# Cross attentions: v as 32-column weights, four heads side by side in PSUM, turned back once a batch

**Profiler page.** The page is one execution under the profiler, slowest core; times in us unless marked ns, Lnnn a source line. Parts: engine busy times, 40 slices in busy tenths (PEclk is TensorE's granted clock), DMA queues, the critical chain, the costliest instruction groups (busy, mean ns, idle before and its releaser), DMA issues. The chain is left out here.

```text
span 2230.1 us, 34135 instructions
## 1 busy us (share of the span) xinstructions
PE 1722.9 (77%) x12269; PEld 1580.9 (71%) x12269; DVE 1560.5 (70%) x2378; ACT 1253.1 (56%) x2388; POOL 805.6 (36%) x427
## 2 busy tenths in 40 slices
PE   5465756655669997999999978996898954999980
PEld 2355545545669996889999976885888844999980
DVE  3998989989956665447767565665767654767756
ACT  4577766756535554447888633332544424888860
POOL 2988887787610000140000143442333344000005
PEclk8786868777789998999999998997999966999995
DMA  5001000001010002035666338001000016665623
GB/s 178 29 30 38 30 29 29 30 30 37 10 38 11 9 5 83 20 107 194 216 222 208 115 101 295 0 0 40 11 10 9 0 47 227 219 223 205 219 96 106
DMA packets 91799, 195.54 MB, mean 88 GB/s; under 512 B 16848, under 2 KB 66640, under 8 KB 80016
## 3 DMA queue, kind: packets, MB, share of 16 engines
q1 hardware_dynamic: 73952, 165.86, 21.7%
q0 software_dynamic: 6144, 16.79, 2.3%
q10 hardware_dynamic: 11568, 11.14, 1.5%
HBM read 150.37 MB, written 43.38 MB: 87 GB/s over the span
## 5 line engine op out<-in xcount | busy, mean ns | idle before, releaser
L87 PE MATMUL e_u<-e_xnt_lo,e_w_hi 128*128 128x256 f32 (+1 forms) x800 | 255.5, 319 | 32.9 <-DVE e_w_lo L2188 14.7
L384 PE MATMUL m_ps_t<-ident,m_h 128*128 128x128 f32 x512 | 102.5, 366 | 219.3 <-DVE m_h L686 189.2
L88 PE MATMUL e_a<-e_w_hi,e_hid_lo 128*128 128x256 f32 x928 | 262.8, 283 | 0.0
L87 PE MATMUL e_a<-e_w_lo,e_hid_hi 128*128 128x256 f32 x928 | 262.7, 283 | 0.0
L89 PE MATMUL e_a<-e_w_hi,e_hid_hi 128*128 128x256 f32 x928 | 262.6, 283 | 0.0
L384 PEld LDWEIGHTS m_ps_t<-ident,m_h 128*128 128x128 f32 x512 | 81.4, 188 | 232.8 <-DVE m_h L686 201.6
L88 PE MATMUL e_u<-e_xnt_hi,e_w_lo 128*128 128x256 f32 (+1 forms) x800 | 242.7, 303 | 0.0
L89 PE MATMUL e_u<-e_xnt_hi,e_w_hi 128*128 128x256 f32 (+1 forms) x800 | 242.2, 303 | 0.0
L671 DVE RECIPROCAL m_quot<-m_quot 128x512 f32<-128x512 f32 x64 | 212.8, 3331 | 27.6 <-POOL m_quot L266 27.3
L1738 DVE TENSOR_TENSOR e_hid_lo<-e_hid,e_hid_hi 128x256 fp32r<-128x256 f32 (+1 forms) x216 | 108.7, 504 | 172.9 <-ACT e_hid_hi L1554 170.7
L1547 ACT ACTIVATE e_hid<-e_u,e_b 128x256 f32<-128x256 f32 (+1 forms) x216 | 115.8, 536 | 138.6 <-PE e_u L89 136.6
(11 more groups left out here) (388 smaller groups left out, 4886.2 us busy)
## 6 DMA issues: line engine op xcount, KB each, us to landing
e_raw<-in_e_W SPq DMA_DIRECT2D x90, 1024.0 KB, 4.8
m_b_all<-m_rows SPq DMA_DIRECT2D x32, 512.0 KB, 3.6
regions<-zeros SPq DMA_DIRECT2D x1, 16384.0 KB, 53.3
sorted_out<-e_block_out ACTq DMA_DIRECT2D x42, 256.0 KB, 2.2
e_block_in<-regions SPq DMA_DIRECT2D x23, 256.0 KB, 3.3
e_b<-in_e_b SPq DMA_DIRECT2D x45, 128.0 KB, 5.0
sorted_in<-zeros SPq DMA_DIRECT2D x1, 4864.0 KB, 18.4
e_block_in<-sorted_in SPq DMA_DIRECT2D x19, 256.0 KB, 5.4
```

The source lines that it names most:

```text
L87: nc.tensor.matmul(out, lh, rl, start=first, stop=False, skip_group_check=skip)
L88: nc.tensor.matmul(out, ll, rh, start=False, stop=False, skip_group_check=skip)
L384: last = nc.tensor.transpose(ps_t[:, b // 2, left:left + P], h[:, at, k, c, b * P:(b + 1) * P], ident[:])
```

**Old kernel.**

| | before |
|---|---|
| median of 3 runs | 2234.47 us |
| profiled execution, its own time | 2231.94 us |
| profiled execution, span | 2230.1 us |
| granted TensorE clock, mean | 0.887 |
| busy: PE / PEld / DVE / ACT / POOL | 1722.9 / 1580.9 / 1560.5 / 1253.1 / 805.6 us |
| first and last product with v | 653.7 us, 1790.7 us |

**Computes.**

```python
q = split_heads(Q @ Wq.T + bq)          # 16 heads of 16 features
k = split_heads(K @ Wk.T + bk)
v = split_heads(V @ Wv.T + bv)
scores = einsum('bhqd,bhkd->bhqk', q, k) / sqrt(16)
probs = softmax(scores, axis=-1)        # the second one: scores + mask first
out = einsum('bhqk,bhkd->bhqd', probs, v)
x = x + out.transpose(0, 2, 1, 3).reshape(B, S, D) @ Wo.T + bo
```

**Patch.** The operands of the product with v change places. v, padded to 32 columns a head (16 features and 16 ones), is the weights, and the turned exponentials move. The results of four heads lie side by side in PSUM partitions (32 each), with queries along the columns, four slots of a batch in one bank. Once a batch ScalarE copies the bank to `heads_t`, TensorE turns it back by four transposes into a new bank `ps_h`, and VectorE divides from there, in two multiplications instead of one. The turned exponentials have one PSUM bank instead of two. Later work of a batch is placed two steps later, and the hardware loop has two rounds instead of three, with more steps unrolled.

```diff
@@ -769,16 +769,16 @@
     HEADS, HD = 16, DM // 16
     SIDES = P // HD
     ROWS = SIDES // 2
-    VW = HD + 1
+    VW = 2 * HD
     NEG = -1e9
     SLOTS = BATCH * ROWS
     UB = 2
     UT, US, UNITS = UB * SEQ, UB * ROWS, BATCH // UB
 
-    TURN, USE, SCALE, HEADS_TURN, PROJECT, ADD = 2, 3, 7, 8, 9, 11
+    TURN, USE, GATHER, BACK, SCALE, HEADS_TURN, PROJECT, ADD = 2, 3, 7, 8, 9, 10, 11, 13
     BODY = 2 * US
     HEAD = ADD
-    LOOPS = (SLOTS - HEAD) // BODY
+    LOOPS = (SLOTS - ROWS - 1 - HEAD) // BODY
 
     with ExitStack() as ctx:
         def sb(n, shape, dt=F32):
@@ -813,17 +813,18 @@
         top = sb("top", [P, ROWS, 4])
         masked_s = sb("masked_s", [P, 2, 4, SEQ]) if masked else None
         probs_t = sb("probs_t", [P, 2, 4 * SEQ])
-        inv_sum = sb("inv_sum", [P, HEADS])
+        heads_t = sb("heads_t", [P, ROWS, SEQ])
+        inv_sum = sb("inv_sum", [P, ROWS, 4])
         mixed = sb("mixed", [P, DM])
         mixed_t = (sb("mixed_hi", [P, KT, SEQ], F32R), sb("mixed_lo", [P, KT, SEQ], F32R))
 
-        ps_s, ps_t, ps_f = ([ps(f"{n}{i}") for i in range(2)] for n in ("s", "t", "f"))
-        ps_o, ps_p = ps("o"), ps("p")
+        ps_s, ps_f = ([ps(f"{n}{i}") for i in range(2)] for n in ("s", "f"))
+        ps_t, ps_o, ps_h, ps_p = ps("t"), ps("o"), ps("h"), ps("p")
 
         names = ("w_loaded w_high w_low side_set variance_ready scale_ready cn_loaded cn_turned cn_high "
                  "cn_low k_ready k_taken v_ready v_taken xn_ready bias_added xn_turned xn_high xn_low q_ready q_scaled "
                  "q_even q_odd scores_ready scores_taken scores_masked shift_ready probs_ready probs_turned "
-                 "probs_copied heads_ready mixed_ready mixed_turned mixed_high mixed_low out_ready x_updated "
+                 "probs_copied heads_ready heads_copied heads_back mixed_ready mixed_turned mixed_high mixed_low out_ready x_updated "
                  "ones_set mask_ready chain")
         s = core.stage_sems(name + "_", names)
         LOADS = 9 + 2 * masked
@@ -907,6 +908,7 @@
                 pe.sem_inc(s["cn_turned"], 1)
                 pe.sem_inc(s["probs_turned"], ROWS)
                 pe.sem_inc(s["heads_ready"], 2)
+                pe.sem_inc(s["heads_back"], 1)
                 pe.sem_inc(s["mixed_turned"], 1)
                 pe.sem_inc(s["out_ready"], 1)
                 pe.wait_ge(s["ones_set"], 1)
@@ -976,9 +978,9 @@
                     if there:
 
                         pe.wait_ge(s["probs_ready"], n + 1)
-                        pe.wait_ge(s["probs_copied"], n + 1)
+                        pe.wait_ge(s["probs_copied"], n + 2)
                         for j in range(4):
-                            last = nc.tensor.transpose(ps_t[c % 2][:, j * SEQ:(j + 1) * SEQ],
+                            last = nc.tensor.transpose(ps_t[:, j * SEQ:(j + 1) * SEQ],
                                                        shifted[:, (c - TURN) % ROWS, j, :], ident[:])
                         last.then_inc(s["probs_turned"], 1)
                     n, t, b, there = at(k, c, USE)
@@ -989,13 +991,22 @@
                         if (c - USE) % US == 0:
                             pe.wait_ge(s["v_taken"], t + 1)
                         if r == 0:
-                            pe.wait_ge(s["mixed_ready"], b + 1)
+                            pe.wait_ge(s["heads_copied"], b + 1)
                         for j in range(4):
                             head = SIDES * (j // 2) + 2 * r + j % 2
-                            last = nc.tensor.matmul(ps_o[:, head * VW:(head + 1) * VW],
+                            last = nc.tensor.matmul(ps_o[j * VW:(j + 1) * VW, r * SEQ:(r + 1) * SEQ],
+                                                    v[:, i, (c - USE) // ROWS % UB, head, :],
                                                     probs_t[:, (c - USE) % 2, j * SEQ:(j + 1) * SEQ],
-                                                    v[:, i, (c - USE) // ROWS % UB, head, :], start=True, stop=True)
+                                                    start=True, stop=True)
                         last.then_inc(s["heads_ready"], 1)
+                    if ends(c, BACK):
+
+                        b = at(k, c, BACK)[2]
+                        pe.wait_ge(s["heads_copied"], 1 + b + 1)
+                        pe.wait_ge(s["mixed_ready"], b + 1)
+                        for r in range(ROWS):
+                            last = nc.tensor.transpose(ps_h[:, r * P:(r + 1) * P], heads_t[:, r, :], ident[:])
+                        last.then_inc(s["heads_back"], 1)
                     if ends(c, HEADS_TURN):
 
                         b = at(k, c, HEADS_TURN)[2]
@@ -1028,6 +1039,7 @@
                 for i, (t, (hi, lo)) in enumerate(zip(raw, split)):
                     nc.scalar.activation(hi[:], t[:], ACT.Copy).then_inc(s["w_high"], 1)
                 ac.sem_inc(s["probs_copied"], 2)
+                ac.sem_inc(s["heads_copied"], 1)
                 nc.scalar.preload_act_table(ACT.Exp)
                 ac.wait_ge(s["side_set"], 1)
 
@@ -1063,12 +1075,18 @@
                     even_heads(t, 0, range(ROWS))
 
                 def step(k, c):
+                    if ends(c, GATHER):
+                        b = at(k, c, GATHER)[2]
+                        ac.wait_ge(s["heads_ready"], 2 + ROWS * b + ROWS)
+                        ac.wait_ge(s["heads_back"], b + 1)
+                        nc.scalar.activation(heads_t[:].rearrange("p r t -> p (r t)"), ps_o[:],
+                                             ACT.Copy).then_inc(s["heads_copied"], 1)
                     n, _, _, there = at(k, c, TURN)
                     if there:
 
                         ac.wait_ge(s["probs_turned"], ROWS + n + 1)
                         ac.wait_ge(s["heads_ready"], n + 1)
-                        nc.scalar.activation(probs_t[:, c % 2, :], ps_t[c % 2][:],
+                        nc.scalar.activation(probs_t[:, c % 2, :], ps_t[:],
                                              ACT.Copy).then_inc(s["probs_copied"], 1)
                     n, t, _, there = at(k, c, 0)
                     if there:
@@ -1171,13 +1189,16 @@
                     if ends(c, SCALE):
 
                         e = at(k, c, SCALE)[2]
-                        dve.wait_ge(s["heads_ready"], 2 + ROWS * e + ROWS)
+                        dve.wait_ge(s["heads_back"], 1 + e + 1)
                         dve.wait_ge(s["mixed_turned"], e + 1)
-                        heads = ps_o[:, 0:HEADS * VW].rearrange("p (h d) -> p h d", d=VW)
-                        link(nc.vector.reciprocal(inv_sum[:], heads[:, :, HD]))
-                        nc.vector.tensor_tensor(mixed[:].rearrange("p (h d) -> p h d", d=HD), heads[:, :, 0:HD],
-                                                inv_sum[:].unsqueeze(2).to_broadcast([P, HEADS, HD]),
-                                                ALU.mult).then_inc(s["mixed_ready"], 1)
+                        heads = ps_h[:].rearrange("p (r j d) -> p r j d", j=ROWS, d=VW)
+                        link(nc.vector.reciprocal(inv_sum[:], heads[:, :, :, HD]))
+                        for m in range(KT):
+                            last = nc.vector.tensor_tensor(
+                                mixed[:, m * P:(m + 1) * P].rearrange("p (r o d) -> p r o d", o=2, d=HD),
+                                heads[:, :, 2 * m:2 * m + 2, 0:HD],
+                                inv_sum[:, :, 2 * m:2 * m + 2].unsqueeze(3).to_broadcast([P, ROWS, 2, HD]), ALU.mult)
+                        last.then_inc(s["mixed_ready"], 1)
                     if there:
                         r = c % ROWS
                         scores = ps_s[c % 2][:].rearrange("p (j t) -> p j t", t=SEQ)
```

**Predicted.** The prediction took TensorE's stream to bound both cross attentions. From 2234 us, -41 for the product with v, +16 for turning back and +4 for the tails gave 2213, say 2214 us, range 2186 to 2262.

**Effect.** The kernel now needs 1.2% less time.

The changed kernel takes 2207.07 us (median of 4 runs, 2204.21 to 2210.47), against 2234.47 us before. The ratio is 0.9882, with a 95% interval of 0.9864 to 0.9900: about 27 us, 1.2%, faster.

What follows compares the result with a forecast made beforehand.

Steps and rivals of the forecast that it cites:

- What bounds the stages: In both cross attentions TensorE sets the pace, busy for 183.0 of 196 us and 172.3 of 190 us.
- The main cause: In the product with v, four heads in four partition quarters run side by side, arithmetic 0.22 us a slot.
- The product's term: Product with v: a slot goes from 0.82 to 0.5 us, 0.32 us less in each of 128 slots, -41 us.
- The turning back: Four added transposes a batch on TensorE, 0.43 us and some latency: 0.5 x 32 = +16 us.
- The longer tail: The tail of each cross attention stage is two steps longer: about +4 us together.
- The waits do not cancel: TensorE's 20.8 us wait for scaled heads passes to ScalarE's copy; this and one buffer less were taken to cancel.
- One bank less for the turned exponentials: ScalarE's copy of transposed probabilities and the next transposes wait on each other more; no size of its own.
- The way to slower: Products with v don't overlap or mode changes eat the saving: kernel near 2264 us; slower by over 0.2%, chance 0.31.

**Why the prediction was right, and which of its terms were off.**

The prediction was 2214 us with a range of 2186 to 2262; the kernel took 2207.07 us. Direction and reason were right, and two terms were mis-sized in opposite ways: the product with its borders gained 17 us more than forecast, and waits and other passes cost some 10 us more. That the time came out within 7 us of the forecast is in part luck.

**What bounds the stages.** The prediction held that TensorE's stream sets the pace of both cross attentions. It does: the groups of that stream and its idle time, taken from the two traces, sum to -28.2 us; the two stages are 28.4 us shorter and the span 27.7 us. With the four transposes of the turning back done twice, the first stage grew by 6.9 us for 7.0 us of added passes.

**The main cause.** The four heads' products with v run at the same time in four quarters of 32 partitions. The eight passes of a slot went from 0.82 to 0.35 us, 113.6 to 46.8 us over both stages. With the same 32-column weights, but all four products of a slot put in one quarter, the product took 127.2 us and the kernel 2257.25 us, slower than the 2237.64 us of the kernel before beside it. Two quarters gave 73.0 us and 2216.80 us. The shorter weight load (107 to 110 ns a record for 192) was there in all three; without the overlap the change of places is a loss.

The Trainium skill, TensorEngine Tiling (Array Packing), Key Properties, says that tiles operate independently and can load and multiply in parallel; the trace agrees, with four passes started 7 ns apart and the eight of a slot done in 0.35 us, where one quarter takes 0.99 us.

**The product's term was too small.** The prediction took 0.5 us for a slot's product with the changes of mode, -0.32 us in each of 128 slots, -41 us. Measured are -66.8 us in the product and +8.4 us in the transposes ahead of it, together -58.4 us, or -0.46 us a slot. Half of the miss is the old price: the one slot that the prediction went by has 0.82 us, the mean of all 128 is 113.6/128 = 0.89 us. The other half is the new one: 0.5 us was taken, and it is (46.8 + 8.4)/128 = 0.43 us. The passes were taken rightly, two rounds of 0.11 us, but 0.28 us was allowed for issue and for going into and out of the quarter mode. The trace has about 0.1 us ahead of the product (the transposes before it take 0.53 us from start to start and not 0.43) and some 0.13 us behind it. It shows them as waits of the weight loads too, here in the changed kernel (start, duration, group, idle before):

```profile
721.20 0.16 PEld L997 LDWEIGHTS x_o<-x_probs_t,x_v 128*32 128x32 f32 x8 [0.17 <-issue]
721.55 0.97 PEld L973 LDWEIGHTS x_s<-x_k,x_q 128*128 128x128 f32 x8 [0.20 <-issue]
```

No load runs ahead of its matmul over either border. The same page of the Trainium skill, in the same section, says that changing the tiling mode drains TensorE. The trace agrees: by the median over both stages, TensorE is 0.17 us without a load before the product and 0.20 us behind it, with one, two and four quarters alike; in the kernel before, the next load starts before the last one has ended.

**The turning back.** Forecast +16 us, measured 16.0 us.

**The longer tail.** Forecast +4 us for both stages. From the start of the last pass of the product to the end of the last pass of the out projection the trace has 4.4 and 4.8 us before, 7.3 and 6.6 us after: +4.6 us.

**The waits do not cancel: the step that failed.** The prediction let TensorE's old wait for the scaled heads pass over to ScalarE's copy, which was to start as soon as the batch's last product ends, and put the loss at nothing. It also read the old wait as 20.8 us, which counts matmul and load records together; the matmuls' own wait was 7.2 us, and the wait for the copy that took its place is 32.9 us. In exchange the matmuls' wait for the low half of the turned heads (the part that VectorE computes for the multiplication by Wo) fell from 23.8 to 11.1 us. Idle time of TensorE in the two stages rose from 37.2 to 49.9 us, +12.7 us, of which 2.0 us lie in the tails. ScalarE's copy starts not when the batch's last product ends but when ScalarE is through with an exponential and another copy: at 1662.21 us of the changed kernel's profile, behind an exponential from 1661.42 and the copy of the high half from 1661.95, while the batch's last product stands at 1658.79 and takes 0.42 us. TensorE's next product waits 1.86 us there. Yet to place that copy one step earlier gave little (ratio to before 0.9859, against 0.9882): the wait turned up one instruction later, at the out projection, for the low half, which VectorE makes after its maximum, and that wait grew from 11.1 to 40.1 us. With VectorE's low half placed ahead of mask addition, maximum and difference as well, the waits fell to 30.7 us and the time to 2182.13 us (ratio 0.9764). So in this step TensorE waits for the later of two ends that are close together. One of them, the low half, stood there before the change too.

**One bank less for the turned exponentials.** The prediction feared that ScalarE's copy of the turned exponentials and the next transposes would wait on each other. In the changed kernel the transposes wait 0.5 us for that copy. With ScalarE's copy of the products and VectorE's low half both placed earlier it is 8.6 us.

**The way to slower.** The prediction gave 2264 us if the four products didn't overlap. The kernel with one quarter, which is just that case, took 2257.25 us.

**What to carry to other kernels.**

- Where TensorE sets the pace and a product has a small side, 32-column weights with outputs in four partition quarters made its passes run together here. Count rounds of passes, add what going into and out of the quarter mode costs (here some 0.2 us a visit), and the transposes that turn the result back. Here a slot's 0.82 us became 0.35 us, and with four slots gathered in one bank the turning back takes 0.49 us a batch.
- The gain on the engine that sets the pace came with longer waits in the same step. Before one of them is removed, look at what the next instruction of that engine waits for, and when it would be ready: here the copy placed earlier gave 3 us by median, the low half 8 us, and both together 25 us.

**What the runs showed of the hardware.**

- In quarter mode the eight passes of a slot (two for each of four heads, as the operands are float32) run as two groups of four. The passes of a group start 7 ns apart, and the second group starts 0.13 us after the first. The records don't name the head, so that each group holds one pass of every head is read from the count.
- At either border of the quarter mode no weight load runs for 0.17 us (into it) and 0.20 us (out of it), by the median, whether the four products lie in one, two or four quarters. The transposes ahead take 0.53 us instead of 0.43.
- The granted clock of TensorE falls to its lower level for short stretches, and they lie elsewhere in each kernel. In the kernel with ScalarE's copy of the products placed one step earlier, the 1.89 us wait ahead of the out projection is followed by 3.1 us at a granted clock of 0.54 (the lower of the two levels is 1.2 GHz, half of 2.4). In the changed kernel a wait of 1.86 us ends 0.43 us sooner, the product runs in between, and the clock stays at 1.00. The windows of the same stretch, first of the changed kernel, then of the one with the early copy (PE, PEld, DVE, ACT, POOL, clock):

```profile
1663.20:1665.70 2.50, 2.50 (x25) 2.46 (x22) 0.00 (x0) 1.73 (x4) 2.00 (x2) 1.00 0.00 0
```

```profile
1663.20:1666.30 3.10, 3.01 (x14) 3.01 (x15) 0.04 (x1) 1.22 (x2) 2.06 (x2) 0.54 0.00 0
```

  The first has 25 passes in 2.5 us, the second 14 in 3.1. The second stage of the changed kernel has three such stretches at other places, the first of them here, and so has that of the kernel before, whose last 6 us are at half clock as well. With the four products in one or two quarters there is none up to the last 3 us of the stage. With the turning back done twice the same waits of up to 1.87 us stand there, and after one stretch at 1589.80 the clock is 1.00 to the end of the stage:

```profile
1635.10:1638.50 3.40, 3.40 (x22) 3.13 (x15) 0.14 (x1) 1.47 (x3) 2.17 (x2) 0.50 0.00 0
```

```profile
1593.20:1777.00 183.80, 158.16 (x1564) 135.74 (x1563) 137.56 (x265) 97.96 (x181) 61.79 (x57) 1.00 0.02 8
```

  So a wait of this length is not always followed by the lower level, and that a wait brings it is not shown. What the three stretches cost can be estimated from the traces: leaving out the product and the turning back, the passes of the two stages take 302.6 us in the changed kernel and 296.9 us with two quarters.
